# FFN one block ahead, row statistics after evictions, low-rank weights in three steps, and softmax operations over whole rows of 2048

**Trace summary.** How to read it: one execution, slowest core, us unless ns; L and a number is a source line. 1 busy time by engine, 2 the same in 40 slices (tenths; PEclk the granted TensorE clock), 3 DMA queues, 4 the chain that set the end, 5 groups by cost and what they waited for, 6 DMA issues and landing times.

```text
span 663.8 us, 10359 instructions; the slowest of 8 cores (658.3 to 663.8 us)
## 1 busy us (share of the span) xinstructions
PE 601.2 (91%) x3379; PEld 333.0 (50%) x3427; DVE 383.4 (58%) x574; ACT 274.5 (41%) x387; POOL 185.5 (28%) x262
## 2 busy tenths in 40 slices
PE   3799496959999999999998899987999999999993
PEld 2475253534554545545454556543545545455451
DVE  4686767765675766757425641565665646656322
ACT  4457312463455534555213541544433534335200
POOL 3733324111342212422323642111121211212113
PEclk9799699898999999999999799988999999999998
DMA  7865432867887798887754972475866557577521
GB/s 234 261 222 172 108 73 81 177 96 172 190 215 191 164 193 194 211 191 163 187 158 130 225 142 69 68 131 96 158 148 171 159 128 169 134 173 159 125 97 63
DMA packets 199655, 102.85 MB, mean 155 GB/s; under 512 B 182994, under 2 KB 186066, under 8 KB 199604
## 3 DMA queue, kind: packets, MB, share of 16 engines
q1 hardware_dynamic: 194980, 85.42, 58.7%
q0 software_dynamic: 4624, 16.78, 6.3%
HBM read 40.31 MB, written 16.78 MB: 86 GB/s over the span
## 4 chain that ended last, share of the span: by engine, by line
PE 72%; DVE 7%; issue 7%; DMA 6%; ACT 4%; POOL 2%; SPq 1%; DVEq 0%; POOLq 0%; ACTq 0%
PE PS L464 16%; PE PS L463 15%; PE PS L442 4%; PE PS L482 4%; PE PS L480 4%; PE PS L481 4%; PE PS L444 3%; PE PS L443 3%; DMA rb<-x 3%; PE PS L376 3%; PE PS L378 2%; PE PS L421 2%; PE PS L381 2%; PE PS L496 2%; PE PS L497 2%
## 5 line engine op out<-in xcount | busy, mean ns | idle before, releaser
L464 PE MATMUL PS<-qk,xTl 128*128 128x512 bf16 x510 | 193.4, 379 | 1.0
L463 PE MATMUL PS<-qk,xTh 128*128 128x512 bf16 x493 | 186.9, 379 | 0.0
L979 POOL TENSOR_TENSOR rb<-rb 128x1024 f32<-128x1024 f32 (+1 forms) x33 | 75.0, 2274 | 298.7 <-DVE rb L688 298.6
L865 ACT ACTIVATE Af<-PS,nm 128x1024 f32<-128x1024 f32 x64 | 71.3, 1114 | 166.9 <-DVE nm L656 166.9
L663 DVE TENSOR_TENSOR Al<-Af,Ah 128x1024 bf16<-128x1024 f32 x64 | 78.4, 1226 | 96.4 <-ACT Ah L867 91.3
L880 ACT ACTIVATE rb<-PS,scal 128x512 f32<-128x512 f32 x64 | 44.2, 691 | 96.2 <-PE PS L465 93.2
L680 DVE SCALAR_TENSOR_TENSOR rb<-rb,PS 128x512 f32<-128x512 f32 x64 | 42.9, 685 | 65.8 <-ACT rb L880 65.8
L463 PEld LDWEIGHTS PS<-qk,xTh 128*128 128x128 bf16 x512 | 50.1, 98 | 59.0 <-issue 0.2
L464 PEld LDWEIGHTS PS<-qk,xTl 128*128 128x128 bf16 x512 | 50.1, 98 | 58.9
L653 DVE TENSOR_REDUCE mx<-PS 128x1 f32<-128x1024 f32 x64 | 75.4, 1215 | 4.1 <-PE PS L444 3.9
L867 ACT ACTIVATE Ah<-PS,nm 128x1024 bf16<-128x1024 f32 x64 | 71.2, 1112 | 0.0
(11 more groups left out here) (108 smaller groups left out, 764.4 us busy)
## 6 DMA issues: line engine op xcount, KB each, us to landing
rb<-x SPq DMA_DIRECT2D x64, 512.0 KB, 4.6
y<-rb POOLq DMA_DIRECT2D x31, 512.0 KB, 3.0
kst<-kern SPq DMA_DIRECT2D x8, 512.0 KB, 8.5
wk_st<-wk SPq DMA_DIRECT2D x1, 512.0 KB, 12.7
wv_st<-wv SPq DMA_DIRECT2D x1, 512.0 KB, 12.8
wq_st<-wq SPq DMA_DIRECT2D x1, 512.0 KB, 8.6
rb<-wo SPq DMA_DIRECT2D x1, 512.0 KB, 3.8
ATh<-Ah SPq DMA_TRANSPOSE x32, 4.4
```

The lines of the kernel that those rows point to most:

```text
L463: e.matmul(bank(4 + n), xTh4[:, slot, c, :], q, start=c == 0, stop=False)
L464: e.matmul(bank(4 + n), xTl4[:, slot, c, :], q, start=False, stop=False)
L865: e.activation(Af[:, at], PS[:, at], Act.Exp, bias=by, scale=1.0, accum_out=as2[:, 2 * (T % 2) + h:2 * (T % 2) + h + 1])
L979: e.tensor_tensor(rb[k][:, at], rb[k][:, at], rb[4 + T % 2][:, at], Alu.add).then_inc(g_out, 1)
```

**Old kernel.**

| what | value |
| --- | --- |
| time before, median of 3 runs | 667.71 us (667.33 to 683.95) |
| time of the profiled execution, slowest core's span | 665.49 us, 663.8 us |
| busy: TensorE, VectorE, ScalarE, GpSimd | 601.2, 383.4, 274.5, 185.5 us |
| 0 to 20 us: TensorE busy, granted clock | 5.82 us, 1.00 |
| 20 to 60 us: TensorE busy, granted clock | 37.56 us, 0.91 |
| 60 to 100 us: the same | 30.31 us, 0.87 |
| 100 to 130 us | 24.63 us, 0.89 |
| 130 to 160 us | 22.03 us, 0.89 |
| 250 to 300 us (loop of sequence 0) | 49.74 us, 1.00 |
| 345 to 380 us (change of sequence) | 31.30 us, 0.90 |
| 380 to 420 us | 39.62 us, 1.00 |
| 420 to 460 us | 33.41 us, 0.91 |
| 550 to 600 us (loop of sequence 1) | 49.69 us, 1.00 |
| 630 to 664 us (tail) | 23.47 us, 0.93 |

**Computes.**

```python
xn = layernorm(x)                                   # 16 x 2048 x 1024, float32
q, k, v = xn @ w_q, xn @ w_k, xn @ w_v              # head dimension 128
A = softmax(q @ k.T / sqrt(128))                    # over 2048 keys
s = ((A @ v) * head_dim_mask) @ w_o
w = clip(round(kernel / scale), -8, 7) * scale      # scale = max(abs(kernel)) / 7
g = silu(xn @ w + bias + (xn @ a) @ b)              # the FFN; a, b of rank 16
y = x + s * g
```

**Modification.**

- The loop runs the FFN of block T + 1 in place of T; in its first turn half of that FFN, because the lists now hold three half FFN blocks of each sequence's start in place of two. The gates move with it.
- Row maximum, exponentials and the subtraction for the low weights take 2048 columns in one instruction each; scores of T + 1 wait for all exponentials of T, and the scores of a block are announced once.
- The low-rank weights are laid out in zeroed memory, so that scaling, a cast and one subtraction make both parts; they come after the first row maximum in VectorE's queue, not before it. The rows of the low-rank product carry one bias row at 32 and one at 80.
- The kernel's maximum is transposed on TensorE after K2, not after t11, and its reciprocal is spread after V5, not V4. V4 stands before t11, Q1 after it. Statistics and some low rows are taken later in the queues of VectorE, and the statistics of sequence 1 after each item's eviction.
- V's eviction takes 144 columns in one copy on ScalarE, and one addition of 144 on VectorE.

```diff
-FIRST = tuple("t0 t1 t2 t3 K0 t4 V0 t5 V1 t6 Q0 t7 V2 t8 K1 t9 V3 t10 Q1 t11 V4 K2 V5 Q2 K3 "
-              "V6 S0 Q3 S1 F0 V7 S2 F1".split())
-SECOND = tuple("K4 V8 K5 V9 Q4 V10 Q5 V11 K6 V12 Q6 V13 K7 V14 S16 Q7 S17 F32 V15 S18 F33".split())
+FIRST = tuple("t0 t1 t2 t3 K0 t4 V0 t5 V1 t6 Q0 t7 V2 t8 K1 t9 V3 t10 V4 t11 Q1 K2 V5 Q2 K3 "
+              "V6 S0 Q3 S1 V7 F0 S2 F1 F2".split())
+SECOND = tuple("K4 V8 K5 V9 Q4 V10 Q5 V11 K6 V12 Q6 V13 K7 V14 S16 Q7 S17 F32 V15 S18 "
+               "F33 F34".split())
...
-                elif kb % 2 == 0 and T % NB > 0:
-                    e.wait_ge(a_exp, 2 * (T - 1) + kb // 2 + 1)
+                elif kb == 0 and T % NB > 0:
+                    e.wait_ge(a_exp, T)
                 ks = cols(kb, 512)
                 e.matmul(bank(kb), Qh[:, qs], Kh[:, ks], start=True, stop=False)
                 e.matmul(bank(kb), Qh[:, qs], Kl[:, ks], start=False, stop=False)
                 mm = e.matmul(bank(kb), Ql[:, qs], Kh[:, ks], start=False, stop=True)
-                if kb % 2 == 1:
-                    mm.then_inc(p_s, 1)
+            mm.then_inc(p_s, 1)
...
                 if t == NB - 2:
-                    ffn(T, 0)
+                    ffn(T + 1, 0)
                 if t % 2 == 0:
                     weights_times_v(T // 2)
-                if t == NB - 2:
-                    ffn(T, 1)
-                elif 0 < t and T < NT - 1:
-                    ffn(T, 0)
-                    ffn(T, 1)
-                if T == NT - 2:
+                if 0 < t < NB - 2:
                     ffn(T + 1, 0)
+                if t < NB - 1:
                     ffn(T + 1, 1)
                 output_product(T)
...
-            if item == "t11":
+            if item == "K2":
                 e.wait_ge(v_kmax, 1)
-                e.wait_ge(v_xl, NPE - 1)
+                e.wait_ge(v_xl, NPE)
                 e.matmul(bank(0, 128)[0:1, :], kmaxc[:, :], identf[:, :],
                          start=True, stop=True, is_transpose=True).then_inc(p_km, 1)
-            elif item == "V4":
+            elif item == "V5":
...
         def low_rank_weights():
-            e.wait_ge(d_b, 16 * 7)
-            e.wait_ge(d_xT[0], 16 * turns(14))
-            e.wait_ge(d_xT[1], 16 * turns(15))
+            e.wait_ge(d_b, 16 * 5)
             e.tensor_scalar(b_st[:, :], b_st[:, :], scal[:, 0:1], None, Alu.mult).then_inc(v_b, 1)
             e.wait_ge(v_b, 1)
-            e.tensor_copy(b_hi[:, :], b_st[:, :]).then_inc(v_b, 1)
+            e.tensor_copy(bstk[:, :], b_st[:, :]).then_inc(v_b, 1)
             e.wait_ge(v_b, 2)
-            e.tensor_tensor(b_lo[:, :], b_st[:, :], b_hi[:, :], Alu.subtract).then_inc(v_b, 1)
-            e.wait_ge(v_b, 3)
-            e.tensor_scalar(b_hi[:, :], b_hi[:, :], rowsel[:, 2:3], None, Alu.mult).then_inc(v_b, 1)
-            e.wait_ge(v_b, 4)
-            e.scalar_tensor_tensor(bstk[:, :], b_lo[:, :], rowsel[:, 3:4], b_hi[:, :],
-                                   Alu.mult, Alu.add).then_inc(v_bstk, 1)
+            e.tensor_tensor(bstk[64:128, :], b_st[64:128, :], bstk[64:128, :],
+                            Alu.subtract).then_inc(v_bstk, 1)
...
         def row_max(T):
-            for h in range(2):
-                e.wait_ge(p_s, 2 * T + h + 1)
-                e.tensor_reduce(mx2[:, 2 * (T % 2) + h:2 * (T % 2) + h + 1], PS[:, cols(h, 1024)],
-                                AX.X, Alu.max).then_inc(v_mx, 1)
-            e.wait_ge(v_mx, 2 * T + 2)
-            e.tensor_reduce(nm[:, T % 2:T % 2 + 1], mx2[:, cols(T % 2, 2)], AX.X, Alu.max,
+            e.wait_ge(p_s, T + 1)
+            e.tensor_reduce(nm[:, T % 2:T % 2 + 1], PS[:, 0:S], AX.X, Alu.max,
                             negate=True).then_inc(v_nm, 1)
 
-        def low_weights(T, h):
-            e.wait_ge(a_exp, 2 * T + h + 1)
-            if T > 0 and h == 0:
+        def low_weights(T):
+            e.wait_ge(a_exp, T + 1)
+            if T > 0:
                 e.wait_ge(d_AT[(T - 1) % 4], 32 * ((T - 1) // 4 + 1))
-            e.tensor_tensor(Al[:, cols(h, 1024)], Af[:, cols(h, 1024)], Ah[T % 2][:, cols(h, 1024)],
-                            Alu.subtract).then_inc(v_al, 1)
+            e.tensor_tensor(Al[:, :], Af[:, :], Ah[T % 2][:, :], Alu.subtract).then_inc(v_al, 1)
 
         def inverse_sum(T):
-            e.wait_ge(a_exp, 2 * T + 2)
-            e.tensor_reduce(asum[:, T % 2:T % 2 + 1], as2[:, cols(T % 2, 2)], AX.X,
-                            Alu.add).then_inc(v_asum, 1)
-            e.wait_ge(v_asum, T + 1)
+            e.wait_ge(a_exp, T + 1)
             e.reciprocal(rs[:, T:T + 1], asum[:, T % 2:T % 2 + 1]).then_inc(v_rs, 1)
...
                 if s == 0 and t % 2 == 0:
                     statistics(17 + t // 2)
                 if t + 3 < NB:
-                    low_weights(T + 3, 0)
-                    low_weights(T + 3, 1)
+                    low_weights(T + 3)
                     inverse_sum(T + 3)
                 if t % 2 == 0:
                     low_h(T // 2)
                     if s == 0:
                         low_rows(16 + t // 2)
-                if t > 0:
-                    gate(T, 0)
-                    gate(T, 1)
+                if 0 < t < NB - 1:
+                    gate(T + 1, 0)
+                if t < NB - 1:
+                    gate(T + 1, 1)
                 if s == 0 and t == NB - 1:
                     statistics(25)
...
         for item in FIRST:
             kind, n = kind_and_number(item)
             if kind == "t":
                 low_rows(n)
-                if n < 7:
-                    statistics(n + 4)
-                elif n == 7:
-                    statistics(11)
-                    statistics(12)
-                elif n < 11:
-                    statistics(n + 5)
                 if n == 3:
                     e.wait_ge(a_wvh, 1)
-                    e.tensor_tensor(wva3[:, :, 160:288], wv_st.rearrange("p (c n) -> p c n", c=NKC),
+                    e.tensor_tensor(wva3[:, :, 144:272], wv_st.rearrange("p (c n) -> p c n", c=NKC),
                                     wva3[:, :, 0:128], Alu.subtract).then_inc(v_wvl, 1)
-                elif 5 <= n < 9:
-                    kernel_abs(n - 5)
-                elif n in (9, 10):
-                    low_rows(n + 3)
-                    kernel_abs(2 * n - 14)
-                    kernel_abs(2 * n - 13)
-                if n == 10:
+                statistics(n + 3)
+                if n >= 4:
+                    kernel_abs(n - 4)
+                if n == 11:
                     e.wait_ge(v_abs, 8)
                     e.tensor_reduce(kmaxc[:, :], km8[:, :], AX.X, Alu.max).then_inc(v_kmax, 1)
-                elif n == 11:
-                    kernel_scale()
-                    low_rows(14)
+                    low_rows(12)
+                    statistics(15)
             elif kind == "V":
                 v_total(n)
-                if n == 4:
+                if n == 5:
                     spread_scale()
                     e.wait_ge(v_scal, 2)
                     low_rows(15)
                     quantize(0, 1)
                     quantize(4, 2)
-                elif n == 5:
                     quantize(1, 3)
-                    quantize(5, 4)
-                elif n == 6:
-                    low_rank_weights()
             elif kind == "Q":
                 q_low(n)
-                if n == 2:
+                if n == 1:
+                    low_rows(13)
+                elif n == 2:
+                    quantize(5, 4)
                     quantize(2, 5)
                     quantize(6, 6)
             elif kind == "K":
                 k_low(n)
-                if n == 3:
+                if n == 2:
+                    kernel_scale()
+                    low_rows(14)
+                elif n == 3:
                     quantize(3, 7)
                     quantize(7, 8)
                     scale_wo()
             elif kind == "S":
                 row_max(n)
-                if n == 2:
+                if n == 0:
+                    low_rank_weights()
+                elif n == 2:
                     statistics(16)
-                low_weights(n, 0)
-                low_weights(n, 1)
+                low_weights(n)
                 inverse_sum(n)
             else:
                 gate(n // 2, n % 2)
         attention(0)
         for i, item in enumerate(SECOND):
             kind, n = kind_and_number(item)
-            if i < 6:
-                statistics(26 + i)
             if i < 8:
                 low_rows(24 + i)
             if kind == "V":
...
                 k_low(n)
             elif kind == "S":
                 row_max(n)
-                low_weights(n, 0)
-                low_weights(n, 1)
+                low_weights(n)
                 inverse_sum(n)
             else:
                 gate(n // 2, n % 2)
+            if i < 6:
+                statistics(26 + i)
         attention(1)
...
-            for h in range(2):
-                if T > 0:
```

(107 more changed lines are left out.)

14 lines of the change are left out of this document (4 added, 10 removed).

**Forecast.** Bound by TensorE or what feeds it, with gains only in projections and pass starts: 8 + 5 + 5 + 3.5 = 21.5 us, plus 7 for the clock, less 6, makes 22.5 us less: 645 us, range 635 to 656.

**After the run.** The edit saved 1.5% of the run time.

The kernel after takes 657.94 us (median of 4 runs) beside 667.59 us before (also 4 runs). The ratio is 0.9848, with a 95% interval of 0.9803 to 0.9893, so the change makes the kernel about 1.5% faster, some 10 us.

A forecast was written before the change was run, and what follows sets the result against it.

The forecast's parts named there:

- the kernel maximum: First projections: asked for after V4, Q1 and K2, over 13 us of matmuls later, its 9.6 us wait gives 8 us back.
- V's eviction: No longer behind a statistics that may wait for a load: 3.5 us back of a 4.6 us TensorE wait.
- waits that reappear: 6 us taken off the gain, since VectorE has the same queue to get through in the projections and pass starts.
- two causes: Pass starts: first row maximum freed from the low-rank weights, 5 us; half an FFN block covering the first output product, 5.
- the clock: Projections and pass starts: granted clocks of 0.87 to 0.91 cost some 19 us; fewer pauses return about 7.
- The first row maximum before the low-rank weights: Start of attention pass: the first row maximum no longer stands behind the low-rank weights, 5 us back.
- The rival, whole rows that delay the scores: Loop: 6.9 us of softmax outgrows 8.6 us of cover in some 24 blocks, about 669 us; chance within 2% 0.19.
- The start: The first 20 us of the kernel, expected to stay as before, like the tail.

**Why the prediction missed: 22.5 us forecast, 10 us measured.**

The forecast was 645 us with a range of 635 to 656, and the kernel takes 657.94. The direction is right, the size less than half, the time outside the range.

By stretches of the traces (mean of the cores) the two attention passes became 10.1 and 4.4 us shorter, while the start and the two stretches of projections became 1.8, 2.4 and 3.5 us longer. The forecast had 8 us back from the kernel maximum and 3.5 from V's eviction, both in the projections, and 6 off for waits that reappear: 5.5 us won there, where 5.9 were lost. That difference is most of the miss. For the passes the forecast had 10 us from two causes and a part of 7 for the clock, where 14.5 came.

**What made the kernel faster** is the FFN one block ahead. With it undone alone, the kernel took 683.58 us beside 678.97 us for the kernel before on the same chip, ratio 1.011 (1.0005 to 1.0218), where the whole change has 0.985; the end of the last matmul in the trace moved from 644.4 to 660.7 us, the two attention passes grew by 10.0 and 8.7 us. A half FFN block now stands before the first output product of each attention pass, and another between the last early scores (S2) and the first scores of the pass (S3). The first cuts the waits for the low part of the attention output from 9.9 to 2.0 us (8.7 with the FFN put back), the second keeps scores from waiting for the longer whole-row softmax: without it the scores of S3 waited 5.76 us, with it 0.29. The prediction had 5 us for the first and nothing for the second, so this term was too small, even with the part of the clock, below, that hangs on it. The FFN's worth, 16.3 us of trace, is measured with the rest of the change present; part of it only repays what whole rows would cost without it, and that share was not measured by itself.

**The kernel maximum, 8 us expected back: nothing came back.** This is the step that failed first. The prediction took the 9.6 us wait as a wait for the maximum alone, which 13 us of matmuls put in between would cover. The stretch from the first K projection to the first scores went from 77.3 to 79.7 us instead. With the old order of the first projections put back alone, the wait for the maximum returned (8.19 us on one core) and the kernel took 655.79 us, ratio 0.980 to the kernel before on its chip, no slower than with the new order. The trace shows the old wait cut into four: two V evictions of 1.84 and 1.83 us, the spread of the scale of 1.71, and 3.25 for the DMA transposes of the last rows. Together they are 8.63 us, where 10.10 stood before on that core; on the mean of the cores the waits of this stretch grew from 8.3 to 9.8 us. VectorE has the same row statistics, low rows and kernel chunks to do before TensorE can go on, and the low rows of blocks 12 to 15 and the DMA transposes of these blocks had moved later with the maximum, so that K3 waited for them. The rest of the 2.4 us is not explained. The 6 us taken off for waits that reappear was meant for this and was too little.

**V's eviction, 3.5 us expected back: the waits grew, from 4.6 to 11.9 us** on the slowest cores, of which 3.7 us are the two just named and 8.2 lie at the change of sequence (4.0 before). The statistics did go behind the eviction, but normalization and low rows of later rows still stand ahead of it. Pass 0 ended earlier (the first K projection of sequence 1, K4, began at 341.9 us on average, before at 347.9), the rows for sequence 1 did not come as much earlier, and TensorE waited for evictions behind them: the stretch from K4 to the first scores of sequence 1 took 67.1 us in place of 63.7. On one core K4 began 10.9 us earlier and the DMA transposes of row block 24, the first behind that pass, were issued 8.4 us earlier. With the row work put behind the evictions alone, that stretch took 63.2 us, about what it was before the change, and the kernel 654.60 us, ratio 0.978. One source of the lateness is the queue that issues transfers: three loads took it 14.37 us, the last waiting for the store of the last output block, with the transposes of row block 24 behind it (19.84 us before, so this is not new). Sent ahead of that load, they went out 5.8 us earlier, yet the stretch shrank by 2 us only, as the next transposes then stood behind the same load. What sets the remaining wait was not tried further.

**The first row maximum before the low-rank weights, 5 us expected.** The mechanism is right, the size off: with the low-rank operations put first again the kernel took 660.52 us, the wait before the second score block (S1) rose from 1.60 to 4.51 us on one core, and the first attention pass grew by 2.3 us.

**The clock, 7 us expected.** From the first K projection to the last matmul, on the mean of the cores, the time fell by 8.7 us, and TensorE's listed waits by 4.4 us (32.2 to 27.8). The other 4.3 us lie outside the waits. Taking each stretch's length outside the waits times what its granted clock lacks, the estimate is 12.9 us lost to the clock before and 6.6 after, all of the difference in the two passes: from the first scores to K4 the granted clock rose from 0.974 to 0.998, in the second pass from 0.988 to 1.000. With the FFN alone put back it was 0.978 and 0.986 there, and the estimate 13.9 us. So 4 to 6 of the 7 us came, and they came with the FFN; in the projections the estimate did not fall (5.7 us before, 6.2 after). How a pause costs twice is seen in the trace of the kernel before: behind a wait of 3.98 us, 16 matmuls of a V product took 4.00 us at a granted clock of 0.50 (1.2 GHz); 12 us earlier those of another V product took 2.12 us at 1.00 (2.4 GHz).

```profile
355.76 2.12 PE L421 MATMUL PS<-wva,xTh 128*128 128x288 bf16 x16
...
368.04 4.00 PE L421 MATMUL PS<-wva,xTh 128*128 128x288 bf16 x16 [3.98 <-DVE Vf L595]
```

The Trainium skill, TensorE: Matmul & The Clock Gate, Part 1, has throttled as the default state and activity as what releases it; the trace agrees as far as that goes, with 0.50 behind the wait.

**The rival, whole rows that delay the scores,** was priced for the loop and does not happen there: TensorE is busy 50.00 of 50 us in it. It does happen at the start of a pass, where less work lies between scores. With row maximum, exponentials and low weights put back in halves of 1024 columns alone, the waits for scores fell from 6.5 to 3.6 us, the second pass took 232.8 in place of 235.4 us, and the kernel 657.30 us, ratio 0.982. That the single instructions are shorter (1.97 against 2 x 1.11 us for the exponentials) did not pay for the later start: a whole-row exponential begins behind the maximum of the whole row, and the next scores behind all exponentials. The Trainium skill, VectorE: DVE Perf Modes, in the section on the TRN2 errata, says that a single large tile pays the latency of SBUF once and many small ones pay it each time; the low weights, read from SBUF, agree, at 2.29 us in one piece against 2 x 1.23 in two.

The start, to the first K projection, was expected to stay and grew by 1.8 us. With the old order of the first projections, which takes the statistics of four row blocks before the first transposes and not of three, it was 23.7 us in place of 24.8, so about 1 us belongs to that order; the other 0.7 us is not explained.

**What to carry to other kernels.**

A wait names the last event, not the work that the queue behind it still has to do. Before a wait is counted as gain, ask what the engines that end it will be doing when the waiter comes earlier: here one wait of 9 us became four, and a pass that ended 6 us earlier met rows that were not ready. Work whose inputs are long there, such as an FFN block computed a turn early, was worth most here just before the places where the pipeline fills.

**What the runs showed that was not expected.**

A load that waited for its buffer held up what stood behind it in the same queue: 14.37 us for three loads, while the low rows of row block 24 had been finished for 6.5 us when its transposes went out. Taking one transfer out of its way moved the block to the next one, 5.8 us earlier for the first transposes and 0.8 us for the row after.

Stretches that an edit did not touch repeat closely between kernels (235.4 us in five kernels for pass 1), so a difference of 2 us can be read from a stretch where the interval of the whole time, about 1% wide, leaves it open.
